# Node rows for sorted edges, picked about the middle of a chunk with bands of 256 and 128 columns

**Profiler page.** One profiled execution on the slowest core, in us unless ns is written; L12 is line 12 of the kernel. 1 busy time (PEld: TensorE's weight loads), 2 busy tenths in 40 slices (PEclk: granted clock), 3 DMA queues, 4 the chain that ended last, 5 costly groups with the idle time before them and its releaser, 6 DMA issues.

```text
span 911.8 us, 21941 instructions
## 1 busy us (share of the span) xinstructions
PE 864.5 (95%) x4808; PEld 696.7 (76%) x4808; DVE 838.4 (92%) x2702; ACT 780.8 (86%) x1577; POOL 561.4 (62%) x503
## 2 busy tenths in 40 slices
PE   0889999999999999999999999999999999999975
PEld 0668788788888888887888888878888888888743
DVE  7888999999999999999999999999999999999764
ACT  1567989899999899999999998999999999989765
POOL 7776666666666666666666666666676666662120
PEclk9989999999999999999999999999999999999998
DMA  8777677777777777777777778777777777785441
GB/s 263 190 210 224 199 237 219 234 239 222 237 228 228 236 217 234 237 221 238 228 231 239 216 233 243 211 238 239 217 241 230 221 245 220 226 247 175 139 138 55
DMA packets 216667, 199.36 MB, mean 219 GB/s; under 512 B 19134, under 2 KB 171898, under 8 KB 216628
## 3 DMA queue, kind: packets, MB, share of 16 engines
q1 hardware_dynamic: 187878, 145.03, 53.0%
q0 software_dynamic: 12624, 25.92, 11.3%
q10 hardware_dynamic: 16126, 28.01, 8.0%
HBM read 145.21 MB, written 53.67 MB: 218 GB/s over the span
## 4 chain that ended last, share of the span: by engine, by line
PE 90%; DVE 3%; issue 2%; ACT 2%; DMA 2%; ACTq 1%; SPq 0%; DVEq 0%
PE hid_ps L954 9%; PE src_ps L963 9%; PE hid_ps L895 7%; PE hid_ps L893 7%; PE hid_ps L894 7%; PE lo_ps L944 7%; PE hi_ps L944 7%; PE lo_ps L887 6%; PE hi_ps L887 6%; PE msg_ps L924 5%; PE src_ps L874 4%; PE small_ps L970 3%; PE msg_ps L893 2%; PE row_ps L970 2%; PE msg_ps L895 2%; PE msg_ps L894 2%
## 5 line engine op out<-in xcount | busy, mean ns | idle before, releaser
L291 POOL DMA_INDIRECT src_rows<-in_x_dram,src_idx x392 | 404.4, 1032 | 109.3 <-issue 96.2
L317 POOL TENSOR_TENSOR ewindow_lo<-ewindow,window_hi 128x640 fp32r<-128x640 f32 x98 | 153.7, 1568 | 224.8 <-DVE epick L762 224.8
L695 DVE TENSOR_SCALAR pick<-place,win_row 128x284 fp32r<-128x284 f16 (+3 forms) x490 | 153.2, 377 | 6.6 <-issue 6.4
L762 DVE TENSOR_SCALAR epick<-count,ewin_node 128x264 fp32r<-128x264 f16 (+4 forms) x490 | 139.0, 351 | 0.0
L944 PE MATMUL hi_ps<-epick,window_hi 128*128 128x264 f32 (+4 forms) x490 | 130.4, 288 | 7.7 <-issue 7.7
L887 PE MATMUL hi_ps<-pick,window_hi 128*128 128x284 f32 (+3 forms) x490 | 130.7, 293 | 7.0 <-DVE window_lo L702 7.0
L713 DVE TENSOR_TENSOR_SCAN max_T<-restart,max_T,spare_ps 128x512 f32<-128x512 bf16 x97 | 124.0, 1278 | 5.4 <-ACT spare_ps L530 5.3
L944 PE MATMUL lo_ps<-epick,ewindow_lo 128*128 128x264 f32 (+4 forms) x490 | 128.9, 296 | 0.0
L887 PE MATMUL lo_ps<-pick,window_lo 128*128 128x284 f32 (+3 forms) x490 | 120.6, 290 | 0.0
L954 PE MATMUL hid_ps<-x_T,u1a 128*128 128x512 f32 x196 | 106.1, 623 | 0.9 <-DVE hid_lo L686 0.9
L963 PE MATMUL src_ps<-hid_T,u 128*128 128x512 f32 x196 | 105.5, 620 | 0.0
(11 more groups left out here) (128 smaller groups left out, 2088.5 us busy)
## 6 DMA issues: line engine op xcount, KB each, us to landing
ewindow<-msg_rows SPq DMA_DIRECT2D x98, 330.0 KB, 3.8
window<-in_x_dram SPq DMA_DIRECT2D x98, 320.0 KB, 3.3
msg_rows<-max_rows ACTq DMA_DIRECT2D x98, 264.0 KB
x_T<-in_x_cols_dram SPq DMA_DIRECT2D x98, 256.0 KB, 3.9
out_dram<-out_rows SPq DMA_DIRECT2D x97, 256.0 KB, 4.1
place<-place_rows SPq DMA_DIRECT2D x98, 128.0 KB, 3.4
restart<-restart_rows SPq DMA_DIRECT2D x98, 128.0 KB
src_rows<-in_x_dram,src_idx POOLq DMA_INDIRECT x392, 3.7
```

The costliest lines, as they stand in the source:

```text
L291: pool.indirect_dma_start(out=src_rows[:, slot, q, :], out_offset=None, in_=x[:, :], in_offset=bass.IndirectOffsetOnAxis(ap=src_idx[:, c, ...
L317: pool.tensor_tensor(ewindow_lo[:, two, :, :], ewindow[:, slot, :, 0:D], window_hi[:, 2 + two, :, :].bitcast(F32), ALU.subtract).then_inc( ...
L695: last = dve.tensor_scalar(pick[:, two, at], place[:, slot, first:end], win_row[:, tile:tile + 1], None, ALU.is_equal)
L762: last = dve.tensor_scalar(epick[:, two, at], count[:, first:end], ewin_node[:, two, tile:tile + 1], None, ALU.is_equal)
```

**Old kernel.**

- time, median of 3 runs: 913.04 us (910.48 to 914.25)
- the profiled execution: its time, its span: 913.67 us, 911.8 us
- TensorE matmul (PE) busy: 864.5 us, 95%
- VectorE (DVE) busy: 838.4 us, 92%
- ScalarE (ACT) busy: 780.8 us, 86%
- GpSimd (POOL) busy: 561.4 us, 62%
- chain that ended last: PE 90%, DVE 3%

**Reference program.**

```python
msg_in = jnp.concatenate([h[src], h[dst], w[:, None]], axis=1)
msg = jax.nn.relu(msg_in @ W1 + b1) @ W2 + b2
agg = jax.ops.segment_max(msg, dst, num_segments=n)
agg = jnp.where((deg > 0)[:, None], agg, jnp.zeros((), h.dtype))
upd_in = jnp.concatenate([h, agg], axis=1)
y = jax.nn.relu(upd_in @ U1 + c1) @ U2 + c2
out = _layernorm(x + y)
```

**Modification.** The window of a chunk is laid so that the middle between the chunk's first and last node falls on its row 320, in place of the first node on its row 0. For that, `x` is passed a second time with 320 rows of zeros ahead of it and 640 behind, and the padded edges at the end get rising node numbers. The bands shrink from 284, 228, 284, 308 and 100 columns to 256, 256, 128, 256 and 128, in the order of tiles 1, 3, 0, 2, 4. The check tests the new bands.

```diff
-    BANDS = ((0, 0, 284), (3, 284, CH), (1, 60, 344), (2, 180, 488), (4, 412, CH))
+    BANDS = ((1, 0, 256), (3, 256, CH), (0, 0, 128), (2, 128, 384), (4, 384, CH))
...
-                first = sp.value_load(bases[0:1, bass.ds(c, 1)], min_val=0, max_val=N)
-                sp.dma_start(window[:, slot, :, :], x[bass.ds(first, WIN), :].rearrange("(k p) f -> p k f", p=P)).then_inc(s_window_in[slot], 16)
+                first = sp.value_load(bases[0:1, bass.ds(c, 1)], min_val=0, max_val=(N + EP) // 2)
+                sp.dma_start(window[:, slot, :, :], x_near[bass.ds(first, WIN), :].rearrange("(k p) f -> p k f", p=P)).then_inc(s_window_in[slot], 16)
...
-            dve.tensor_scalar(place_h[:, :], dst_f[:, :], dst_f[:, 0:1], None, ALU.subtract).then_inc(s_place, 1)
+            own(dve.tensor_tensor(ends_f[:, :], dst_f[:, 0:1], dst_f[:, CH - 1:CH], ALU.add))
+            own(dve.tensor_scalar(middle_i[:, :], ends_f[:, :], 0.5, None, ALU.mult))
+            dve.tensor_copy(middle[:, :], middle_i[:, :]).then_inc(s_middle, 1)
+            dve.wait_ge(s_middle, 1)
+            dve.tensor_scalar(place_h[:, :], dst_f[:, :], middle[:, 0:1], float(FRONT), ALU.subtract, ALU.add).then_inc(s_place, 1)
...
-            pe.wait_ge(s_lists_f, 1)
-            pe.transpose(row_ps[0:1, 0:NC], dst_f[:, 0:1], ident[0:NC, 0:NC]).then_inc(s_base_T, 1)
+            pe.wait_ge(s_middle, 1)
+            pe.transpose(row_ps[0:1, 0:NC], middle[:, 0:1], ident[0:NC, 0:NC]).then_inc(s_base_T, 1)
...
-                                             start=(tile == 0), stop=(tile == 4))
+                                             start=(tile == 1), stop=(tile == 4))
...
+    a = _np.ascontiguousarray(_np.pad(x, ((320, 640), (0, 0))))
```

More of the change, by code:

```diff
@@ L3, with gnn_layer @@
 from contextlib import ExitStack
-def gnn_layer(nc, x, src, dst, edge_weight, W1, b1, W2, b2, U1, c1, U2, c2, src_cols, dst_near, dst_grid, dst_cols, next_cols, w_rows_in, x_cols, out):
+def gnn_layer(nc, x, src, dst, edge_weight, W1, b1, W2, b2, U1, c1, U2, c2, src_cols, dst_near, dst_grid, dst_cols, next_cols, w_rows_in, x_cols, x_near, out):
     F32, F32R, BF16, F16 = mybir.dt.float32, mybir.dt.float32r, mybir.dt.bfloat16, mybir.dt.float16
@@ L38, in gnn_layer @@
     WIN = 5 * P
-    assert TAIL % Q == 0 and EP > N and x.shape[0] >= N + WIN
+    FRONT = WIN // 2
+    assert TAIL % Q == 0 and EP > N and x_near.shape[0] >= FRONT + (N + EP) // 2 + FRONT
     RESTART = -3.0e38
@@ L43, in gnn_layer @@
     assert ROWS >= E + WIN
-    BANDS = ((0, 0, 284), (3, 284, CH), (1, 60, 344), (2, 180, 488), (4, 412, CH))
+    BANDS = ((1, 0, 256), (3, 256, CH), (0, 0, 128), (2, 128, 384), (4, 384, CH))
     EBANDS = ((0, 0, 264), (3, 264, CH), (1, 56, 364), (2, 156, CH), (4, 372, CH))
-    PICKS = sum(b - a for _, a, b in EBANDS)
+    PICKS, EPICKS = sum(b - a for _, a, b in BANDS), sum(b - a for _, a, b in EBANDS)
     GRID = CH // Q
-    AT_LEAST = ((284, P), (344, 2 * P), (488, 3 * P))
-    BELOW = ((59, P), (179, 2 * P), (283, 3 * P), (411, 4 * P), (CH - 1, WIN))
+    AT_LEAST = ((0, 0), (128, P), (256, 2 * P), (384, 3 * P))
+    BELOW = ((127, 2 * P), (255, 3 * P), (383, 4 * P), (CH - 1, WIN))
     STEP_AT_LEAST = (56, 156, 264, 372, CH)
@@ L104, in gnn_layer @@
         dst_f = sb("dst_f", [NC, CH], F32)
+        ends_f, middle_i, middle = sb("ends_f", [NC, 1], F32), sb("middle_i", [NC, 1], I32), sb("middle", [NC, 1], F32)
         w_f = sb("w_f", [NC, 3, CH], F32)
@@ L150, in gnn_layer @@
         ewindow_lo = sb("ewindow_lo", [P, 2, 5, D], F32R)
-        epick = sb("epick", [P, 2, PICKS], F32R)
+        epick = sb("epick", [P, 2, EPICKS], F32R)
         out_rows = sb("out_rows", [P, SLOTS, Q, D], F32)
@@ L165, in gnn_layer @@
         s_split, s_moved = sem("s_split"), sem("s_moved")
-        s_lists_f = sem("s_lists_f")
+        s_lists_f, s_middle = sem("s_lists_f"), sem("s_middle")
         s_src_in = [sem(f"s_src_in{k}") for k in range(SLOTS)]
@@ L654, in _ @@
             for n, (j, limit) in enumerate(AT_LEAST + BELOW):
-                full = NC if j < TAIL or n >= len(AT_LEAST) else NC - 1
-                last = dve.tensor_scalar(flags[0:full, at + n:at + n + 1], dst_f[0:full, j:j + 1], dst_f[0:full, 0:1], float(limit), ALU.subtract,
+                last = dve.tensor_scalar(flags[:, at + n:at + n + 1], dst_f[:, j:j + 1], middle[:, 0:1], float(limit - FRONT), ALU.subtract,
                                          ALU.is_lt if n < len(AT_LEAST) else ALU.is_ge)
@@ L1021 @@
         a = _np.ascontiguousarray(inputs[name])
-        if name == 'x':
-            a = _np.pad(a, ((0, 640), (0, 0)))
         arrays[f"in_{name}_dram"] = a
@@ L1029 @@
     src, dst = _np.asarray(inputs['src']), _np.asarray(inputs['dst'])
-    near = _np.concatenate([dst[:1], dst, _np.full(pad + 1, n, dst.dtype)])
+    near = _np.concatenate([dst[:1], dst, n + _np.arange(pad + 1, dtype=dst.dtype)])
     quarter = dst[::4]
@@ L1051 @@
     args.append(nc.dram_tensor("in_x_cols_dram", a.shape, _mybir.dt.from_np(a.dtype), kind="ExternalInput").ap())
+    a = _np.ascontiguousarray(_np.pad(x, ((320, 640), (0, 0))))
+    arrays["in_x_near_dram"] = a
+    args.append(nc.dram_tensor("in_x_near_dram", a.shape, _mybir.dt.from_np(a.dtype), kind="ExternalInput").ap())
     out = nc.dram_tensor("out_0_dram", tuple(x.shape), _mybir.dt.float32, kind="ExternalOutput").ap()
```

**Predicted.** The prediction took TensorE to bound the kernel, with VectorE close behind. From 913 us it took 17 for the selection, added 2 for VectorE and 0.7 for setup: about 899 us, with 893 to 907 holding 8 times in 10.

**Outcome.** The kernel now needs 1.0% less time.

The kernel after the change takes 903.25 us (median of 6 runs, 901.43 to 904.25) against 912.84 us before: a ratio of 0.9897, 95% interval 0.9879 to 0.9915, or 9.6 us less. The time lies inside the range of the prediction, 4 us above the 899 us that it named.

A forecast was written before the change was run, and what follows sets the result against it.

The forecast's parts named there:

- TensorE bounds the kernel: In the steady part TensorE is busy for a whole 100 us stretch at full granted clock, VectorE close behind at 96%.
- 0.46 ns a column, narrow or wide, and so 0.18 us a chunk: In TensorE's selection of node rows, 388 fewer columns at 0.46 ns each save 0.18 us a chunk.
- The rival that priced the narrow matmuls at 0.11 us each: In the selection, narrow matmuls of 128 columns take 0.11 us each, leaving 8 us of gain; no chance of its own given.
- The strong form: Four narrow selection matmuls can't hide their weights, 0.19 us each instead of 0.06; kernel about 944 us; slower had chance 0.04.
- VectorE keeps up: VectorE's comparisons feeding the selection shorten by about 0.09 us a chunk; with 0.3 us idle it should keep up.
- 2 us for chunks in which it would not keep up: Allowance of 2 us added to the forecast time for chunks where VectorE does not keep up with TensorE.
- The setup: Before the first load, three small dependent steps for each chunk's middle at about 0.2 us each add 0.7 us once.
- The forecast's 17 us for these chunks: The selection's 0.18 us a chunk, over about 95 chunks in the steady state, saves 17 us.

**Why the prediction came close and where it was wrong.**

**TensorE bounds the kernel: held.** It is busy all the time in the steady part before and after. With the two narrow bands left out, the kernel took 871.1 us. With VectorE relieved of their comparisons while TensorE kept ten selection matmuls (the narrow ones down to 32 columns), it took 902.7 us, as after the change.

**The step that failed: 0.46 ns a column, narrow or wide, and so 0.18 us a chunk.** It took TensorE's time in the selection as proportional to columns. Measured are 0.10 us, from 2.11 to 2.01 us for the selection and the product behind it, and a chunk fell from 8.664 to 8.559 us. Each selection matmul loads 128 weight columns of its own, and these loads start 0.10 to 0.12 us apart, whether the matmuls have 32, 128 or 256 columns. At 0.46 ns a column that is the time of about 250 columns. A narrower matmul ends early and TensorE then waits for the next weights: whether the narrow bands have 32, 128 or 256 columns, the time hardly moves (902.7, 903.25 and 905.9 us). In the last of these TensorE multiplied 1280 columns in each bank, more than the 1204 before the change, and the kernel was still faster than the 912.8 us then. With only 64 weight columns in the narrow matmuls it fell to 889.1 us. So what came off the selection is the part of the wide bands that stood above the floor: four matmuls of 284 columns at 0.13 us and two of 308 at 0.14 came down to 0.12. The bands of 228 and 100 columns had cost the floor already, and cost it still as 256 and 128. Two of 308 columns before, in the chain of waits (start us, us, what):

```profile
453.45 0.14 PE hi_ps L887
453.59 0.14 PE lo_ps L887
```

With this alone, and VectorE's comparisons as long as before, the kernel took 906.6 us, so about 6 of the 9.6 us; the rest needed VectorE's part as well.

The Trainium skill, "TensorE: Matmul & The Clock Gate", section "LDWEIGHTS (loading the stationary operand)", has the load's time go with its columns, at 1/1.2 ns each; an estimate from that is 107 ns for 128 columns and 53 ns for 64. The traces agree in the spacing of the loads, 0.10 to 0.12 us with 128 columns and 0.06 with 64; the record of one load is longer, 0.19 and 0.13 us. The section "Back-to-back issue gap" of the same page of the Trainium skill says that the step from matmul to matmul is set by both the load and the product. The traces show both limits: up to 256 columns the step is that of the load, about 0.12 us, and with 284 and 308 columns it is 0.13 and 0.14.

**How the rows were misread.** The forecast took 0.05 us, the time of the first matmul of 100 columns in the chain of before, as proof that a narrow matmul costs little. But that matmul's weights had been loaded during those of 308 columns ahead of it: the load starts at 453.43 us, the matmul's step at 453.73.

```profile
453.43 0.19 PEld L887 LDWEIGHTS hi_ps<-pick,window_hi 128*128 128x128 f32 x1
```

The row below it showed the second matmul of the same width at 0.11 us, and the forecast put that down to the product behind. It is the floor. Another row of the same chain fits it: four transposes of 128 columns, each with its own load, took 0.12 us each, where 0.46 ns a column would be 0.06.

```profile
452.21 0.49 PE msg_ps L924 x4
```

**The rival that priced the narrow matmuls at 0.11 us each**, named as a milder form with 8 us of gain, was the right mechanism and came within 2 us of the 9.6 measured. Its 8 us is what is left of 17 when two of the narrow matmuls cost 0.05 us more each; by its words it was all of them, and the three that the sum had at 0.06 us would leave only 3 us. The traces bear out two: the last two matmuls, once of 100 columns and now of 128, took 0.16 us before and 0.17 after, so that only the two in the midst of the stage fell short. The strong form, 0.19 us each and a slower kernel, took the length of a load's record for its cost; successive loads overlap, so that only their spacing of 0.10 to 0.12 us counts.

**VectorE keeps up: held, with little to spare.** Its comparisons for a chunk became 0.21 us shorter (1.57 to 1.36 us), where 0.09 was forecast. The forecast took off 2 us for chunks in which it would not keep up; relieving it brought nothing (902.7 us), so this term was not needed. But with its comparisons put back to 1204 columns and TensorE's matmuls as changed, the kernel took 906.6 us, so that without VectorE's part some 3 us of the gain would have been lost.

**The setup: held.** Three small steps for the middle of a chunk were forecast at 0.7 us; VectorE's first comparison starts 0.75 us later. In the profiled execution little of that was left further on: the first start of an instruction that runs once a chunk came 0.2 us later.

**The sum.** From that first start to the last, 97 chunks on, the kernel took 9.7 us less (829.7 to 820.0 us), against 9.6 measured. The forecast's 17 us for these chunks was too high by the part of the narrow bands, partly balanced by the 2 us that it took off for VectorE. That these two misses ran against each other is luck: without the 2 us the forecast would have been 6 us off in place of 4.

**What to carry to other kernels.**

In this kernel a matmul that loads its own 128 weight columns costs the greater of its columns and that load; the two meet near 256 columns, about 0.12 us. Below that, cutting columns brought nothing and widening cost next to nothing (2.7 us for 512 columns more a chunk); what saves time is a matmul fewer (0.09 to 0.10 us each) or fewer weight columns. In a chain of waits a short step is cheap only if the steps behind it do not grow by as much, so a narrow piece is priced together with its neighbours.

**What the runs showed of the hardware that was not expected.**

Matmuls of 32 columns, at 0.02 us in the chain, left the time of the kernel as it was: the matmul of 256 columns behind them grew from 0.12 to 0.21 us. Weight loads have records of 0.19 us each and yet start every 0.10 to 0.12 us, and with 64 weight columns, at 0.13 us, every 0.06.
